# A DLRM tower with a CIN layer pair: slot-wise job orders, spaced gathers, w1 loaded behind the pair weights, and loads in two or three parts

### Which function is being tuned?

```python
# B=2048, F=39 features, D=16
e = stack([tbl_f[ids[:, f]] for f in range(39)], axis=1)     # (B, 39, 16)

def cin_layer(h, h0, W, b):
    z = einsum('bhd,bmd->bhmd', h, h0)
    z = z.reshape(z.shape[0], -1, z.shape[-1])
    return relu(einsum('oc,bcd->bod', W, z) + b[None, :, None])

y0 = cin_layer(e, e, W0, b0)                                 # (B, 128, 16), from 39*39 products
direct1 = cin_layer(y0[:, :64], e, W1, b1)                   # (B, 128, 16), from 64*39 products
z = sum(concatenate([y0[:, 64:], direct1], axis=1), axis=-1) # (B, 192)
h = concatenate([z, dense_ctx], axis=1)                      # (B, 208)
h = maximum(h @ W_top1 + b_top1, 0.0)                        # 512
h = maximum(h @ W_top2 + b_top2, 0.0)                        # 256
y = h @ W_top3                                               # (B, 1)
```

### What does the change do?

Slot 0 runs p0 to p5 of tile 0, then the four q jobs of tile 1, then p6 to p9; slot 1 begins with p0 to p2. TensorE weighs 1 job behind in slot 0, 2 in slot 1, 3 in slot 2 and 5 from then on. The "x" job is gone: the steps between jobs (`x`: the high and low part of `xt`; `y0`, `y1`: the layers' outputs; `w1`: the split of `w1s`) have their places by slot in `ACT_AT` and `DVE_AT`. The split of `w1s` moves from before slot 0 to the end of slot 0 (ScalarE) and into slot 1 (VectorE). Only two tiles are gathered at once; of the next 30 gathers each waits for a step of the first two slots, the rest run in the slots from 2 on. The first half of `w1s` is asked for once `qa` and `qb` have landed, the second after the high part of tile 0. `xf` of tile 1 comes from DRAM instead of from `xg`. Tile 0's `xm` comes in three parts, every other tile's in two, each asked for when the products that read its buffer two tiles before are done. `TOP_LOAD_AT` goes from 3 to 5, the low part of `xt` is always VectorE's, and 12 more matmuls (`WARM`) run ahead of tile 0's broadcasts. Semaphore declarations and helper renamings are left out.

```diff
@@ -58,45 +58,56 @@
 ORDER = [("q", 0), ("q", 1), ("p", 0), ("p", 1), ("q", 2), ("p", 2), ("q", 3), ("p", 3), ("p", 4),
-         ("x", 0), ("p", 5), ("p", 6), ("p", 7), ("p", 8), ("p", 9)]
-AHEAD = [("p", 0), ("p", 1), ("p", 2)]
-ORDER_FIRST = AHEAD + [job for job in ORDER if job not in AHEAD]
+         ("p", 5), ("p", 6), ("p", 7), ("p", 8), ("p", 9)]
+ORDER_0 = [("p", 0), ("p", 1), ("p", 2), ("p", 3), ("p", 4), ("p", 5), ("q", 0), ("q", 1), ("q", 2), ("q", 3),
+           ("p", 6), ("p", 7), ("p", 8), ("p", 9)]
+ORDER_1 = [("p", 0), ("p", 1), ("p", 2), ("q", 0), ("q", 1), ("p", 3), ("q", 2), ("p", 4), ("q", 3),
+           ("p", 5), ("p", 6), ("p", 7), ("p", 8), ("p", 9)]
+assert sorted(ORDER_0) == sorted(ORDER_1) == sorted(ORDER)
 LAST_Q = ("q", NQ // 2)
 NPJ = NP1 // 2
 NJV = NPJ // NV
 LAST_P = ("p", NPJ - 1)
-GATHER_AHEAD = 3
+SPACED = 2
+SPACED_AT = [(0, ("p", 0)), (0, ("p", 1)), (0, ("p", 3)), (0, ("p", 4)), (0, ("p", 5)), (0, ("q", 0)), (0, ("q", 0)),
+             (0, ("q", 1)),
+             (0, ("q", 1)), (0, ("q", 2)), (0, ("q", 2)), (0, ("q", 3)), (0, ("p", 6)), (0, ("p", 7)), (0, ("p", 8)),
+             (0, ("p", 9)), (1, ("p", 0)), (1, ("p", 1)),
+             (1, ("p", 2)), (1, ("q", 0)), (1, ("q", 1)), (1, ("p", 3)), (1, ("q", 2)), (1, ("p", 4)), (1, ("q", 3)),
+             (1, ("p", 5)), (1, ("p", 6)), (1, ("p", 7))]
 GATHERS_AT = (0, 0, 1, 1, 2, 3, 4, 5, 6, 7)
 POOL_FROM = 2
-POOL_LOW = POOL_LATE = [("p", 3), ("p", 7)]
+POOL_LOW = [("p", 3), ("p", 7)]
 POOL_LAST = [("p", 1), ("p", 4), ("p", 7)]
-X_POOL = 6
 WHOLE_HEAD = [("q", 0), ("q", 1), ("q", 2)]
 WHOLE_EARLY = [job for job in ORDER if job != LAST_Q]
-WHOLE = WHOLE_LATE = [("q", 0), ("q", 2), ("p", 0), ("p", 1), ("p", 2), ("p", 4), ("p", 6), ("p", 8)]
+WHOLE = [("q", 0), ("q", 2), ("p", 0), ("p", 1), ("p", 2), ("p", 4), ("p", 6), ("p", 8)]
 WHOLE_LAST = [("p", 0), ("p", 2)]
-LAG = 5
-LAG_FIRST = 3
+LAG = (1, 2, 3) + (5,) * (NT - 3)
 LOW_LAG = 2
+WARM = 12
 NB = 2
 NZ = 9
 NS = 6
 NX = 3
-TURNED = 2
+TURNED = 1
 W1_HALVES = (slice(0, NP1 // 2), slice(NP1 // 2, NP1))
-TURN_AT = (4,)
-Y_LOW_AT = 13
-Y_SPREAD_AT = (2, 5)
-TOP_LOAD_AT = 3
-Y0_AT = ORDER.index(LAST_Q) + LAG + 1
-Y1_AT = 5
-X_LOW_AT = ORDER.index(("x", 0)) + 3
+TOP_LOAD_AT = 5
+ACT_AT = {0: {("q", 3): ("y0",), ("p", 9): ("w1",)},
+          1: {("p", 0): ("y1",), ("p", 1): ("x2",), ("q", 3): ("y0",), ("p", 9): ("x3",)}}
+DVE_AT = {0: {("p", 5): ("x1",), ("p", 3): ("r0",), ("p", 9): ("y0",)},
+          1: {("p", 2): ("x2",), ("p", 3): ("y1", "w1"), ("p", 9): ("y0", "x3")}}
+for t in range(2, NT):
+    x = (f"x{t + 2}",) if t + 2 < NT else ()
+    y = ("y0",) if t + 1 < NT else ()
+    ACT_AT[t] = {("p", 2): ("y1",), ("p", 4): x, ("p", 7): y}
+    DVE_AT[t] = {("p", 3): ("y1",), ("p", 7): x, ("p", 8): y}
...
 def order(t):
-    return ORDER_FIRST if t == 0 else ORDER
+    return ORDER_0 if t <= 0 else ORDER_1 if t == 1 else ORDER
 def load_parts(u):
-    return ((0, 2), (2, NG1)) if u == 0 else ((0, 4), (4, NG1)) if u == 1 else ((0, NG1),)
+    return ((0, 2), (2, 6), (6, NG1)) if u == 0 else ((0, 4), (4, NG1))
...
+SPREAD_AT = {(0, ("p", 8)): ((1, 0), (1, 1)), (1, ("p", 8)): ((2, 0), (2, 1))}
+for t in range(2, NT - 1):
+    SPREAD_AT[t, ("p", 7)] = ((t + 1, 0),)
+    SPREAD_AT[min((tj for tj in ZJ if tj[0] == t + 1), key=ZJ.index)] = ((t + 1, 1),)
...
-            def load(u, chosen=(0, 1)):
+            def load(u, part):
+                g0, g1 = load_parts(u)[part]
                 if u >= 2:
-                    sp.wait_ge(s_prod, N_PROD[u - 2, LAST_P])
-                for part, (g0, g1) in enumerate(load_parts(u)):
-                    for m in range(XG) if part in chosen else ():
-                        one = rows(u).rearrange("(g m s) d -> m g (s d)", g=NG1, m=XG)[m:m + 1, g0:g1, :]
-                        sp.dma_start(xm[m * HB:(m + 1) * HB, u % 2, g0:g1, 0:cols(u)],
-                                     one.to_broadcast([HB, g1 - g0, cols(u)])).then_inc(s_load[u][part], 16)
+                    sp.wait_ge(s_prod, N_PROD[u - 2, ("p", NJV + g1 // 2 - 1)])
+                for m in range(XG):
+                    one = rows(u).rearrange("(g m s) d -> m g (s d)", g=NG1, m=XG)[m:m + 1, g0:g1, :]
+                    sp.dma_start(xm[m * HB:(m + 1) * HB, u % 2, g0:g1, 0:cols(u)],
+                                 one.to_broadcast([HB, g1 - g0, cols(u)])).then_inc(s_load[u][part], 16)
             turn(0, range(NG[0]))
             store(0)
-            turn(1, range(TURN_AT[0]))
             sp.wait_ge(s_store[0], 16)
-            load(0)
-            turn(1, range(TURN_AT[0], NG[1]))
-            store(1)
-            sp.wait_ge(s_store[1], 16)
-            load(1, (0,))
-            for u in range(2, NT):
+            for part in range(3):
+                load(0, part)
+            for u in range(1, NT):
                 store(u)
                 sp.wait_ge(s_store[u % 2], 16 * (u // 2 + 1))
                 fetch(u)
-                load(u - 1, (1,) if u == 2 else (0, 1))
+                if u == 1:
+                    load(1, 0)
+                elif u == 2:
+                    load(1, 1)
+                    load(2, 0)
+                elif u == 3:
+                    load(2, 1)
+                else:
+                    load(u - 1, 0)
+                    load(u - 1, 1)
                 if u == TOP_LOAD_AT:
                     sp.wait_ge(s_zero, 2)
                     sp.dma_start(htb[0:DENSE, :], dense_d).then_inc(s_top, 16)
@@ -430,7 +450,8 @@
                     sp.dma_start(t3s[:, :], t3_d).then_inc(s_top, 16)
                     sp.dma_start(bt1s[:, :], bt1_d).then_inc(s_top, 16)
                     sp.dma_start(bt2s[:, :], bt2_d).then_inc(s_top, 16)
-            load(NT - 1)
+            load(NT - 1, 0)
+            load(NT - 1, 1)
...
-            for u in range(GATHER_AHEAD):
+            for u in range(SPACED):
                 for g in range(NG[u]):
                     gather(u, g)
-            done = 0
-            for t in range(NT):
-                for n, job in enumerate(order(t)):
-                    if job[0] == "p" and t + GATHER_AHEAD < NT and job[1] in GATHERS_AT:
+            spaced = [(u, g) for u in range(SPACED, NT) for g in range(NG[u])]
+            pool.wait_ge(s_r0, 1)
+            gather(*spaced.pop(0))
+            pool.wait_ge(s_y2, 1)
+            gather(*spaced.pop(0))
+            for weighed in SPACED_AT:
+                pool.wait_ge(s_main, N_MAIN[weighed])
+                gather(*spaced.pop(0))
+            for t in range(2, NT):
+                now = [spaced.pop(0) for _ in GATHERS_AT if spaced]
+                for job in order(t):
+                    if job[0] == "p" and now:
                         pool.wait_ge(s_prod, N_PROD[t, job])
-                        for g in range(NG[t + GATHER_AHEAD]):
-                            if GATHERS_AT[g] == job[1]:
-                                gather(t + GATHER_AHEAD, g)
-                    if n == X_LOW_AT and X_POOL <= t + 2 < NT:
-                        pool.wait_ge(s_lo_p, done)
-                        x_low(pool, t + 2)
-                        pool.wait_ge(s_xt, t + 3)
+                        for ug, at in zip(now, GATHERS_AT):
+                            if at == job[1]:
+                                gather(*ug)
                     if tile_of(t, job) is not None and on_pool(t, job):
                         split_low(pool, t, job, s_lo_p)
-                        done = N_LO_P[t, job]
...
-            act.wait_ge(s_piece[0][NG[0] - 1], 16)
-            act.dma_start(w1s[:, 0:NP1 // 2, :], w1_d[:, 0:NP1 // 2, :]).then_inc(s_w1, 16)
-            act.dma_start(w1s[:, NP1 // 2:NP1, :], w1_d[:, NP1 // 2:NP1, :]).then_inc(s_w1, 16)
+            act.wait_ge(s_qab, 32)
+            act.dma_start(w1s[:, W1_HALVES[0], :], w1_d[:, W1_HALVES[0], :]).then_inc(s_w1[0], 16)
             act.wait_ge(s_qt, 1)
             act.activation(qh[:, :, :], qt[:, :, :], ACT.Copy, scale=0.5).then_inc(s_qh, 1)
             x_high(0)
+            act.dma_start(w1s[:, W1_HALVES[1], :], w1_d[:, W1_HALVES[1], :]).then_inc(s_w1[1], 16)
             act.wait_ge(s_qw, 2)
             act.wait_ge(s_ql, 1)
             act.wait_ge(s_bias, 32)
             for tj in HEAD:
                 squares(*tj)
-            act.wait_ge(s_w1, 32)
-            for half in W1_HALVES:
-                act.activation(ph[:, half, :], w1s[:, half, :], ACT.Copy).then_inc(s_ph, 1)
             layer0_out(0)
             x_high(1)
...
+            def w1_high():
+                for k, half in enumerate(W1_HALVES):
+                    act.wait_ge(s_w1[k], 16)
+                    act.activation(ph[:, half, :], w1s[:, half, :], ACT.Copy).then_inc(s_ph, 1)
             for t in range(NT):
-                for n, job in enumerate(order(t)):
+                for job in order(t):
                     u = tile_of(t, job)
                     if job[0] == "q" and u is not None:
                         squares(t, job)
```

(117 more changed lines are left out.)

### Where does the old version spend its time?

How to read it: one execution, slowest core, us unless ns; L and a number is a source line. 1 busy time by engine, 2 the same in 40 slices (tenths; PEclk the granted TensorE clock), 3 DMA queues, 4 the chain that set the end, 5 groups by cost and what they waited for, 6 DMA issues and landing times.

```text
span 247.9 us, 2161 instructions; the slowest of 8 cores (239.6 to 247.9 us)
## 1 busy us (share of the span) xinstructions
PE 211.0 (85%) x720; PEld 132.6 (54%) x720; DVE 156.4 (63%) x168; ACT 96.5 (39%) x134; POOL 121.0 (49%) x103
## 2 busy tenths in 40 slices
PE   0228116569999999999999999999999999998996
PEld 0217105336744545566466646655665566566985
DVE  2133207034795398789967886886698669957802
ACT  2127021052522425345635635364535344424612
POOL 3778775504385067817883888478004301603300
PEclk9999755759999999999999999999999999999999
DMA  6484746671389958953694589289859995000000
GB/s 126 115 230 102 132 89 115 108 169 18 45 118 189 262 55 117 209 101 51 147 207 67 61 199 189 39 73 195 159 57 109 198 186 96 3 0 0 0 0 4
DMA packets 29546, 26.89 MB, mean 108 GB/s; under 512 B 15292, under 2 KB 19444, under 8 KB 29534
## 3 DMA queue, kind: packets, MB, share of 16 engines
q1 hardware_dynamic: 26542, 24.64, 54.6%
q0 software_dynamic: 2560, 0.66, 3.8%
q10 hardware_dynamic: 432, 1.45, 1.8%
HBM read 25.96 MB, written 0.66 MB: 107 GB/s over the span
## 4 chain that ended last, share of the span: by engine, by line
PE 75%; another core or an unknown queue 9%; ACT 4%; DVE 4%; DMA 3%; issue 2%; POOL 1%; SPq 1%; ACTq 0%
PE y1p L725 32%; PE y0p L725 12%; PE y1p L742 5%; PE y1p L735 5%; PE y1p L736 5%; PE bb L697 5%; DMA qb<-in_qb 3%; DVE z L604 2%; ACT z L503 2%; PE y L706 1%; PE y0p L763 1%; PE bb L777 1%; ACT ph L541 1%; PE y0p L735 1%
## 5 line engine op out<-in xcount | busy, mean ns | idle before, releaser
L443 POOL DMA_INDIRECT xg<-in_table,idx x80 | 83.2, 1040 | 60.7 <-DVE z L604 41.9
L604 DVE TENSOR_TENSOR z<-xm,y 128x1024 f32<-128x1024 f32 (+1 forms) x90 | 95.7, 1098 | 15.3 <-PE y L706 11.1
L725 PE MATMUL y1p<-z,w1s 128*128 128x512 f32 (+1 forms) x232 | 98.5, 557 | 0.7 <-ACT r L524 0.7
L725 PEld LDWEIGHTS y1p<-z,w1s 128*128 128x128 f32 x232 | 44.9, 195 | 35.6 <-issue 30.4
L359 POOL TENSOR_TENSOR zl<-z,zh 128x1024 fp32r<-128x1024 f32 (+1 forms) x15 | 33.0, 2200 | 45.8 <-ACT zh L569 45.5
L503 ACT ACTIVATE z<-bb 128x1024 f32<-128x1024 f32 (+2 forms) x35 | 28.5, 838 | 51.0 <-PE bb L697 37.1
L569 ACT ACTIVATE zh<-z 128x1024 fp32r<-128x1024 f32 (+1 forms) x32 | 30.3, 951 | 35.1 <-DVE z L604 35.1
L697 PE MATMUL bb<-xt,sel 103*128 103x512 f32 (+1 forms) x61 | 29.3, 558 | 13.7 <-DVE xt L365 8.4
L725 PE MATMUL y0p<-z,qw 128*128 128x512 f32 (+1 forms) x84 | 38.1, 589 | 0.0
L359 DVE TENSOR_TENSOR zl<-z,zh 128x1024 fp32r<-128x1024 f32 (+1 forms) x23 | 26.0, 1132 | 6.2 <-ACT zh L569 6.2
L725 PEld LDWEIGHTS y0p<-z,qw 128*128 128x128 f32 x84 | 18.0, 216 | 15.1 <-issue 12.6
(11 more groups left out here) (63 smaller groups left out, 127.7 us busy)
## 6 DMA issues: line engine op xcount, KB each, us to landing
xm<-feature_rows SPq DMA_DIRECT2D x24, 640.0 KB, 15.7
xm<-feature_rows SPq DMA_DIRECT2D x8, 256.0 KB
xm<-feature_rows SPq DMA_DIRECT2D x4, 384.0 KB
xg<-in_table,idx POOLq DMA_INDIRECT x80
w1s<-in_w ACTq DMA_DIRECT2D x2, 640.0 KB
xm<-feature_rows SPq DMA_DIRECT2D x4, 320.0 KB, 6.7
feature_rows<-xg SPq DMA_DIRECT2D x7, 80.0 KB
t1s<-in_t SPq DMA_DIRECT2D x1, 512.0 KB
```

Of the source, the lines that this page charges most:

```text
L443: pool.indirect_dma_start(xg[:, k, :], None, table, bass.IndirectOffsetOnAxis(idx[:, k:k + 1], 0))\
L604: dve.tensor_tensor(z[at], xm[:, t % 2, 2 * j:2 * j + 2, c], y2[:, v, c].unsqueeze(1).to_broadcast([P, 2, cols(t)]), ALU.mult).then_inc(s_ ...
L725: mm = pe.matmul(y[:, c0], (qw if job[0] == "q" else w1s)[r, c, :], z[r, k, k0, c0], start=(c == 0), stop=(job[0] == "p" and c == NP1 - 1))
```

### How fast was the old version?

| what | value |
|---|---|
| time, median of 3 runs | 254.35 us (253.37 to 272.33) |
| time of the profiled execution | 249.67 us |
| its span, slowest core (core 2) | 247.9 us |
| spans of all 8 cores | 239.6 to 247.9 us |
| TensorE (PE) busy | 211.0 us, 85% |
| VectorE (DVE) busy | 156.4 us, 63% |
| ScalarE (ACT) busy | 96.5 us, 39% |
| GpSimd (POOL) busy | 121.0 us, 49% |
| DMA | 26.89 MB, mean 108 GB/s |

### What did the forecast say?

TensorE was taken as the bound from 60 us on, so only the first 60 us could gain: 254.35 - 12 + 2 = 244.3 us, 8 times in 10 between 237 and 252 us.

### Faster or slower?

Slower: a run takes 1.1% more time than it did.

The changed kernel takes 254.06 us (median of 20 runs, 252.0 to 254.63). Over 20 runs the kernel before has a median of 252.32 us, 2 us under the one that stood at the top. The ratio is 1.0113, with a 95% interval of 1.0082 to 1.0145: the change makes the kernel about 1% slower.

What follows compares the result with a forecast made beforehand.

Steps and rivals of the forecast that it cites:

- The term of +2 us: Second half of tile 1's load may come late, behind features through DRAM and gathers waiting for matmuls: 2 us lost.
- the strongest way to the other side: Slot 1: tile 2's store waits for gathers, tile 1's second half behind it; TensorE idle some 8 us: 259 us.
- The term of -12 us: First 60 us, core 2: p jobs hide ScalarE's 13.8 us wait and keep the clock up; 12 of 19 us won.
- the 9.7 us that the prediction left standing: ScalarE's wait ahead of tile 0's layer-0 output on core 2: 9.7 us, staying because every product needs that output.
- The 4 us forecast for a core without such waits: First 60 us of an undisturbed core such as core 4: gains some 4 us of 9.6 us lost.
- the step that the later slots stay bound by TensorE: From 60 us on: TensorE busy without a gap at full clock, so two-part loads change nothing there.

Runs made afterwards that it cites:

- the kernel with the stand removed: The changed kernel with the second half of tile 1's load asked for right behind the first, ahead of tile 2's store: 246.6 us (median of 4).

### Why was the prediction wrong?

The prediction was 244.3 us, faster by 4%: 12 us won in the first 60 us, because p jobs would fill a stand of ScalarE, and 2 us lost, because tile 1's features come later and the second half of tile 1's load may. Measured was a kernel 1.1% slower, 252.32 to 254.06 us. Both terms were mis-sized, and the small one made the outcome. (The 254.35 us that it started from was itself 2 us high.)

**The main cause: TensorE stands some 10 us around slot 1, on every core, because the second half of tile 1's load comes late.** The change makes each gather of tile 2 wait for a step of slot 0, so tile 2's store goes out at 45.5 us on core 4. The sync engine's queue asks for the second half of tile 1's load behind that store and behind reading the features back, at 48.3 us, while the DMA engines have stood nearly idle since 39 us. VectorE waits 9.4 us for it there, and 9.4 to 12.9 us on the eight cores; TensorE is idle 10.4 to 12.4 us from 40 to 80 us, where it was idle 0 to 6.1 us before. Slot 1 now begins with three p jobs, and the low part of tile 2's features stands behind the third of them in VectorE's order, so nothing else can run. Three one-part edits of the changed kernel show it. With that half asked for behind the first, at 29.6 us, the median core of die 1 falls from 246.2 to 237.9 us, and the kernel's four executions take 242.2 to 248.0 us, against 250.9 to 255.6 us for the seven of the kernel before on that chip. With only tile 2's gathers not spaced, the load is asked for 6.5 us sooner and core 4 ends 6.4 us sooner. With tile 2's q jobs first in slot 1, VectorE still waits 7.6 us for the load, but TensorE works on and die 1's median is again 237.9 us (three cores of the other die stand 9.1 to 11.5 us at a wait of ScalarE in slot 2 in that run, so that the kernel's time, 256.8 us in the median, shows no gain).

**The term of +2 us was that loss, and it was 8.3 us** (246.2 less 237.9 us). The prediction saw the chain, that the gathers wait for matmuls and the half load may come late, and put it as the strongest way to the other side with 8 us idle. But it put both late arrivals at 2 us in its sum, with no row behind that price, and gave a slower kernel 7 chances in 100. The order of slot 1 stands in the diff, and so does the place of tile 2's features in VectorE's order: reading them together would have shown that a late half stops all three engines.

**The term of -12 us was about -4 us by the spans.** It took one core's trace before, where ScalarE had stood 13.8 us in tile 1's squares for something that the profile doesn't resolve, and counted this wait as hidden behind p jobs and the clock as kept up. But the wait isn't tied to that place. In the kernel with the stand removed, the slowest core has 10.3 us of it at the first squares of tile 0 (about the 9.7 us that the prediction left standing) and 5.1 us at the output of tile 0's layer 1, where TensorE stands 4.7 us with it. Nor is the clock kept up there: behind a stand of 9.4 us TensorE is granted 0.56 from 20 to 30 us and 0.76 from 30 to 40 us. That core's span is 243.9 us against 247.9 us of the slowest before: 4 us. By the times of these few executions it may be more, 5 to 8 us. By the spans, 8.3 - 4 is 4.3 us; the slowest core's goes up 4.4 us (247.9 to 252.3), the times 1.1%, that is 2.8 us.

**The 4 us forecast for a core without such waits came out, but by luck.** Die 1's median goes from 242.2 to 237.9 us with the stand removed. The forecast had these 4 us in the first 60 us. On three of die 1's four cores next to nothing is won there: after 60 us TensorE still has 173.6, 176.3 and 176.2 busy us ahead of it in the kernel before (cores 4, 5 and 7), and 173.9, 176.6 and 175.6 us with the stand removed, at the same granted clock within 0.01. What these cores gain is idle time later on. In the kernel before, VectorE waits 11.2 to 13.5 us for tile 2's load on cores 4 to 7 (11.2 us on core 4, until 80.1 us), and TensorE is idle 2.7 to 4.3 us from 80 to 100 us; with the change it is idle 0.3 us there. So the step that the later slots stay bound by TensorE, and that loads in two parts change nothing there, was wrong: it was read on core 2, which has no such gap, in rows that end at 70 us. The load of tile 2 now comes in two parts, and the weights of the dense layers, which followed right behind it, are asked for two tiles later. Which of these did it, or the gathers' new places, wasn't tried.

**What held.** TensorE starts sooner: by 40 us core 4 has done 18.5 us of the kernel's own matmuls (21.95 less 3.49 for the 12 extra ones) where it had done 15.8. And the gain under the stand belongs to the change: in the kernel before, asking for the same half at once changes nothing beyond the noise (ratio 0.9992, interval 0.9892 to 1.0091).

**What stays open** is ScalarE's wait. In the kernel with the stand removed, holding back the other two parts of tile 0's load shortened it on core 1 from 10.3 us to 5.9 and 2.2 us and left none on core 0 (8.3 us), but 5.0 and 6.2 us on cores 2 and 3. Its source wasn't found.

### What carries over to other kernels?

Gathers spaced out to spare the DMA engines hold up everything that stands behind their store in an in-order queue, also loads that don't need them. Before spacing, follow the queue: what is asked for behind this, when is it needed, and what else could each engine do until then. Ask for what is needed first, and put work that doesn't depend on it ahead of it in every engine's order. A term that rests on an unresolved wait of one core should be small: such a wait can come back elsewhere. And "bound by TensorE from here on" has to be read on more than one core: core 2 had no gap there, and four others did.

### What did the runs show of the hardware?

- A store of tile rows to DRAM (80 KB) and the wait for it mostly cost 2.3 to 2.9 us in the changed kernel (2.43 us from 45.48 to 47.91 us on core 4), and once 4.2 us (core 5), before the reading transfer could be issued. The Trainium skill (DMA: Bandwidth & Descriptors, section Two DMAs through the same engine are not ordered) has it that only the completion semaphore orders two such transfers, the same queue doesn't; by that, this wait can't be left out, and what can be moved is what stands behind it. No run here tried without it.
- ScalarE stood at waits whose producers were done by the profile, up to 17.7 us at a time, in the traces of all seven kernels: on cores 5 to 7 in the changed one, on three or all of cores 0 to 3 in the six others; the place moved when the program changed (tile 0's output, its first squares, tile 1's squares, the output of layer 1, slot 2). On core 0 of the kernel before, for one, the last matmul of tile 0's layer 0 ended at 24.2 us, and ScalarE took up its output at 40.1 us. The Trainium skill (Runtime: NRT & Kernel Launch, section Instruction fetch mechanics) says that each engine's instructions come in blocks over a DMA queue of its own, at a cost mostly hidden. Whether these waits are such fetches no run here shows; the profile's rows of instruction queues don't speak for it, as in the five longest waits (14.2 to 17.7 us) they have no packet.
- The 12 extra matmuls (3.5 us at 15.05 us on core 4) filled a gap, and the 12 matmuls of tile 0's layer 0 behind them took 2.75 us instead of 3.63 us. The profile gives a granted clock of 1.00 for both, so its rows don't show that the clock made the difference. Where they do show a low one, 0.52 on core 5 of the changed kernel behind ScalarE's stand of 9.6 us, the same 12 took 5.28 us.

```profile
15.05 3.49 PE L816 MATMUL bb<-sel 128*128 128x512 f32 x12 [0.46 <-issue]
19.77 2.75 PE L758 MATMUL y0p<-z,qw 128*128 128x256 f32 x12
...
21.78 3.63 PE L725 MATMUL y0p<-z,qw 128*128 128x256 f32 x12
```

The last row is the kernel before. The 0.9 us doesn't come through whole on this core: ScalarE took up the output 1.5 us late (24.11 us, the matmul before it ended at 22.65).
